# Causal attention of one stage, computed four heads at once by products over 32 rows

## The chip, the cores and the metric

One NeuronCore of a Trainium2 chip runs the whole program. The metric is the device time of one execution in microseconds (us). Engines are called by their names in the profile: PE is TensorE's matmul part and PEld its weight loads, DVE is VectorE, ACT is ScalarE, POOL is GpSimd.

## What is computed

The program is a small tower of layers over x of shape 8 x 373 x 64 (batches, tokens, features). The change is in one of them, a feed-forward layer that holds a causal attention with four heads and, for each head, four experts that have queries of their own and share the head's keys and values:

```
sx = einsum('bsh,ndh->bnsd', x, hl_w) + hl_b          # 4 heads of 16 features
pad = sx == 0
q = einsum('bnsd,neod->bneso', sx, wq)                # 4 experts per head
k = einsum('bnsd,nod->bnso', sx, wk)
v = einsum('bnsd,nod->bnso', sx, wv)
scores = einsum('bnesd,bntd->bnest', q, k) * d ** 0.5 + causal
att = softmax(scores, axis=-1)
qkv = einsum('bnest,bntd->bnesd', att, v)
qkv = where(pad[:, :, None], 0.0, qkv)
```

Everything is float32. Batches are independent here.

## The kernel before

A stage of the program is a block in which each engine has a loop of its own, and semaphores tie the loops together. The next stage starts when all engines have left the block. The stage with the change stands between the layer norm `f1_ln` and the gating stage `g1`; in the trace its tiles have names that begin with `f_`.

The helper `attention` (line 907) builds it with a Python list of steps. The four heads lie at partitions 0, 32, 64 and 96 of the tile `q_t`, 16 rows each. The key tile `k_t` holds four copies of the keys, each with zeros outside its own head's 32 rows, so a product over all 128 rows gives one head's scores. A *unit* is one head with one expert; a batch has 16 units and the stage eight batches, 128 units. Each unit has three steps, one for each tile of 128 queries (the last has 117). Step `qt` sees only keys up to its own tile: 128, 256 or 373 of them.

For each step PE computes scores (line 953) and adds the causal mask to the last 128 columns by a second product in bfloat16 (line 956), DVE takes the row maximum (line 1034), ACT computes exp(score - maximum) (line 1007), PE transposes the probabilities tile by tile (line 964), DVE (even steps, line 1056) or ACT (odd steps, line 1021) copies them out of PSUM, and PE multiplies them with the values (line 975; 17 columns, the last one a column of ones that gives the row sum). After a head's four experts DVE divides by the sums (lines 1212 and 1213) and zeroes padded entries (line 1215).

Ahead of each batch's units comes its preparation, which is not overlapped with them: transposes of the input (line 985), the head projections (lines 1173 and 1175), four query projections (line 1180), keys (line 1181) and values (line 1183), with copies by DVE and ACT between them.

On PE the order around the middle of a batch is written by hand: scores of step i+2, transposes of step i, products of step i-1:

```
                    for i in range(steps):
                        if i + 2 < steps:
                            scores(c, i + 2)
                        turn(c, i)
                        if i > 0:
                            products(c, i - 1)
```

A float32 product is two passes on PE: the trace shows two weight loads and two matmuls for each. A transpose is one pass.

## Time and profile before

| | us |
|---|---|
| median of 3 runs | 2793.99 (2793.56 to 2795.13) |
| the profiled execution | 2801.02 |
| its span, first to last instruction | 2799.2 |
| the stage, from the end of the norm before to its last DVE instruction | 1179.4 to 1758.2 |
| PE busy in the window 1180 to 1760 | 535.2 |
| DVE busy there | 288.4 |
| ACT busy there | 270.5 |

The profile is of one execution. "Busy" for PE counts matmuls from their start to the end of their way through the array, so it overlaps between neighbours; for costs the distance between two starts is the better measure. The slices of the page show PE busy at 9 tenths all through the stage, a plateau that no other engine has there.

### The profile page before, as it was taken

To read this page: it belongs to the slowest core of one execution; us is meant where nothing else is said; L and a number is where in the kernel's file an instruction comes from. 1 tells how busy PE (TensorE), PEld (TensorE's weight loads), DVE (VectorE), ACT (ScalarE), POOL (GpSimd) and SP (SyncE) were. 2 spreads that over 40 slices of the span, in tenths; PEclk is the share of its full clock that TensorE was granted. 3 is DMA by queue.
4 is the path that set the end of the run, shared out by engine and by line. 5 is a ranking of instruction groups with operands and counts; after the bars stand their busy time and mean duration, and the time that the engine had idled before them with its cause. 6 is when DMAs were issued, how large, how long until landed. Compare 5 with 4: busy or idle time off the path is not lost. (4 is left out here: it accounts for less than half of the span.)

```text
span 2799.2 us, 35892 instructions
## 1 busy us (share of the span) xinstructions
PE 1992.1 (71%) x10124; PEld 1404.7 (50%) x10124; DVE 1781.6 (64%) x2828; ACT 1033.9 (37%) x1817; POOL 608.0 (22%) x513
## 2 busy tenths in 40 slices
PE   2727777636777555699999999424989987857277
PEld 1413334413443243477777777413656765645255
DVE  6689999479999866555544544466555555461445
ACT  1444454244444222244444444102433433321033
POOL 0058888128888400000000000000000000000000
PEclk9969999778999767899999999556999998877678
DMA  2025444004444210000000000000000000000000
GB/s 106 5 52 123 115 122 113 3 3 118 115 115 118 59 51 0 0 1 0 0 0 0 0 0 0 0 0 1 0 0 0 0 0 0 0 0 8 3 0 11
DMA packets 42745, 87.15 MB, mean 31 GB/s; under 512 B 8005, under 2 KB 25669, under 8 KB 42053
## 3 DMA queue, kind: packets, MB, share of 16 engines
q1 hardware_dynamic: 42693, 86.56, 12.0%
q8 instruction: 20, 0.33, 0.0%
q14 instruction: 32, 0.26, 0.0%
HBM read 84.24 MB, written 1.53 MB: 31 GB/s over the span
## 5 line engine op out<-in xcount | busy, mean ns | idle before, releaser
L730 DVE TENSOR_TENSOR_SCAN hidden<-keep,add_ps 128x746 f32<-128x746 f32 x256 | 423.1, 1692 | 2.0 <-ACT add_ps L703 1.3
L698 ACT ACTIVATE keep<-steps,decay 128x744 f32 x256 | 233.6, 916 | 237.3 <-DVE hidden L730 237.3
L1034 DVE TENSOR_REDUCE f_neg_max<-f_s_ps 128x1 f32<-128x128 f32 (+2 forms) x384 | 161.4, 420 | 189.6 <-PE f_s_ps L956 189.5
L953 PE MATMUL f_s_ps<-f_k,f_q 128*128 128x128 f32 (+2 forms) x768 | 263.5, 428 | 18.0 <-DVE f_values L1207 18.0
L657 PE MATMUL y_ps<-flipped,early_weights 128*128 128x512 f32 (+3 forms) x512 | 193.0, 500 | 64.8 <-POOL flipped L782 64.8
L953 PE MATMUL a_s_ps<-a_k,a_q 128*128 128x373 f32 x432 | 196.5, 551 | 49.7 <-DVE a_values L1458 43.2
L1007 ACT ACTIVATE f_probs<-f_s_ps,f_neg_max 128x128 f32<-128x128 f32 (+2 forms) x384 | 180.4, 470 | 126.4 <-DVE f_neg_max L1034 116.4
L782 POOL TENSOR_TENSOR flipped<-hidden,c_all 128x746 f32<-128x746 f32 x128 | 209.5, 1637 | 51.0 <-DVE hidden L730 50.8
L975 PEld LDWEIGHTS f_o_ps<-f_values,f_turned 128*128 128x128 f32 x1536 | 203.8, 193 | 5.3 <-ACT f_turned L1021 2.9
L1034 DVE TENSOR_REDUCE a_neg_max<-a_s_ps 128x1 f32<-128x373 f32 x216 | 117.9, 546 | 135.5 <-PE a_s_ps L953 134.9
L975 PE MATMUL f_o_ps<-f_values,f_turned 128*128 128x17 f32 x1536 | 201.0, 245 | 3.0 <-ACT f_turned L1021 2.1
L1007 ACT ACTIVATE a_probs<-a_s_ps,a_neg_max 128x373 f32<-128x373 f32 x216 | 123.2, 571 | 138.5 <-DVE a_neg_max L1034 138.0
L657 PEld LDWEIGHTS y_ps<-flipped,early_weights 128*128 128x128 f32 x512 | 87.8, 189 | 168.4 <-POOL flipped L782 128.4
L975 PE MATMUL a_o_ps<-a_values,a_turned 128*128 128x65 f32 x1296 | 170.4, 268 | 0.1
L975 PEld LDWEIGHTS a_o_ps<-a_values,a_turned 128*128 128x128 f32 x1296 | 161.6, 192 | 1.7
L964 PE MATMUL f_t_ps<-early_weights,f_probs 128*128 128x128 f32 x768 | 151.6, 279 | 1.2 <-ACT f_probs L1007 1.2
L634 PE MATMUL b_ps<-bc_parts,spread 128*128 (+1 forms) x256 | 65.8, 340 | 110.3 <-DVEq L708 97.6
L718 DVE TENSOR_TENSOR add_ps<-drive,b_ps 128x746 f32<-128x746 f32 x128 | 117.8, 921 | 22.4 <-PE b_ps L634 22.4
L953 PEld LDWEIGHTS f_s_ps<-f_k,f_q 128*128 128x128 f32 x768 | 120.4, 198 | 21.0 <-issue 19.1
L1564 PEld LDWEIGHTS m_y_ps<-late_weights,m_hidden 128*128 128x128 f32 x768 | 102.7, 194 | 43.2 <-ACT m_hidden L1575 17.6
L1551 PE MATMUL m_h_ps<-flipped,late_weights 128*128 x256 | 111.2, 534 | 17.4 <-ACTq L1570 17.4
L772 POOL TENSOR_TENSOR add_half<-drive,b_half 128x373 f32<-128x373 f32 x128 | 117.5, 918 | 8.0 <-DMA b_half<-bc_rows 8.0
(350 smaller groups left out, 3756.9 us busy)
## 6 DMA issues: line engine op xcount, KB each, us to landing
c_all<-bc_rows SPq DMA_DIRECT2D x128, 373.0 KB, 3.5
b_half<-bc_rows SPq DMA_DIRECT2D x128, 186.5 KB, 4.0
late_weights<-w SPq DMA_DIRECT2D x1, 3441.0 KB, 10.8
early_weights<-w SPq DMA_DIRECT2D x1, 2165.5 KB, 19.2
rows<-r SPq DMA_DIRECT2D x1, 2128.0 KB, 13.2
x_sb<-x SPq DMA_DIRECT2D x1, 1544.0 KB, 6.4
sel_f<-sel SPq DMA_DIRECT2D x1, 1024.0 KB, 14.8
a_in_line<-a_o SPq DMA_DIRECT2D x64, 11.7 KB
```

Source lines behind the costliest of these rows:

```text
L657: mm = pe.matmul(y_ps[:, h * wide + lo:h * wide + hi], ident, seen[u % 8][:, lo:hi], start=False, stop=(n == NS - 1), skip_group_check=True)
L698: act.activation(both(keep[u % 2])[:, :, 1:T], of_pair(steps, h, c)[:, :, 1:T], ACT.Exp, scale=decay[:, 1, h * NS + n:h * NS + n + 1]).the ...
L718: ins = dve.tensor_tensor(both(add_ps[:, 0:wide]), of_pair(drive, 0, c), b_ps[:, :, 0:T], ALU.mult)
L730: dve.tensor_tensor_scan(hidden[u % 2], keep[u % 2], add_ps[:, h * wide:(h + 1) * wide], 0.0, ALU.mult, ALU.add)\
L772: pool.tensor_tensor(add_half[:, :], of_pair(drive, 1, c)[:, 1, :], b_half[:, n % 2, :], ALU.mult).then_inc(half_made.sem, 1)
L782: pool.tensor_tensor(seen[u % 8], hidden[u % 2], c_all[(u // 2) % 2], ALU.mult).then_inc(seen_ready.sem, 1)
L953: mm = pe.matmul(s_ps[:, i % 3, 0:w], q_of(u, qt), k_of(u, w), start=True, stop=not causal)
L964: mm = pe.transpose(t_ps[:, i % 2, kt * P:(kt + 1) * P], probs[:, i % 3, kt * P:(kt + 1) * P], ident)
L975: mm = pe.matmul(o_ps[:, (u // group) % 2, o:o + width], turned[:, i % 2, kt * P:(kt + 1) * P], v_of(u, kt), start=(kt == 0), stop=(kt == ...
L1007: act.activation(probs[:, i % 3, 0:w], s_ps[:, i % 3, 0:w], ACT.Exp, bias=neg_max[:, i % 3:i % 3 + 1])\
L1034: dve.tensor_reduce(neg_max[:, i % 3:i % 3 + 1], s_ps[:, i % 3, 0:score_width(i % NT)], AX.X, ALU.max, negate=True)\
L1551: pe.matmul(h_ps[:, i % slots, 0:TP], W(f"{name}_w1", e * EH, (e + 1) * EH), pairs(flipped)[:, c, s, PADL:PADL + TP], start=True, stop=Tru ...
```

## The change

The stage no longer uses `attention`; it has loops of its own. What follows is what they do.

- The four heads of one expert are computed together. Such a set is called a *quad* here: 32 of them (8 batches x 4 experts), each the work of four units. The loop runs over pairs of batches, eight quads a turn, and the last turn is written out apart.
- Scores are products over 32 rows: one head's rows of `q_t` against the same rows of `k_t`, written to a PSUM bank of its own, four heads one after the other on PE (`scores`, line 1295 of the changed file). `k_t` has one copy of the keys.
- The mask is added by bfloat16 products of the same shape, 32 rows each: four for every head and tile, with 32 moving columns each (line 1299).
- The scores serve only for the maxima. DVE writes the negated maximum of each query into `tops`, PE transposes that tile (`top_rows`, line 1307), DVE adds it to the queries (`shift`, line 1468) in a row in which the keys hold a one (`k_one`). A second set of products, keys as stationary operand and shifted queries as moving one, gives score minus maximum with keys on the partitions (`shifted`, line 1352), with masks again (line 1358). ACT takes exp of two heads at a time. The probabilities need no transpose.
- The values are the stationary operand of the product with the probabilities (`products`, line 1374): 32 columns for each head, written to 32 partitions of one bank; the moving operand has 373, 245 and 117 columns. The result is copied by DVE and transposed back (`turn`, line 1312). This product runs one quad later than its exp.
- The preparation of a batch is cut into six pieces, and each is put behind a key tile of the quads of the batch before (`ahead`), in two of the same four PSUM banks that `shifted` uses. ACT copies all of them out.
- DVE divides into `weighted`; POOL does the last multiplication with `present`.
- PSUM of `s_ps` is four banks taken in turn: a product waits until the bank's last content, four places earlier, has been read. `r_ps` is two pairs of banks in turn.
- The second weights tensor gets 1,057 more columns for the masks, 541 KB in its one load.

```diff
+MR = 32
...
+                quads, lead = 2 * LE, 18
+                head_sets = ((0, 1, 2, 3),)
+                in_order = [n for heads in head_sets for n in heads]
...
+                q_t = [sb(f"f1_q{k}", [P, LE, TP], F32, ctx) for k in range(2)]
+                k_t = [sb(f"f1_k{k}", [P, MR // 32, TP], F32, ctx) for k in range(2)]
+                values = [sb(f"f1_values{k}", [P, NT, LH, 32], F32, ctx) for k in range(2)]
+                present = [sb(f"f1_present{k}", [P, NT, LH, LD], F32, ctx) for k in range(2)]
+                tops = [sb(f"f1_tops{k}", [P, NT, P], F32, ctx) for k in range(2)]
+                q_shifted = [sb(f"f1_q_shifted{k}", [P, TP], F32, ctx) for k in range(2)]
+                probs = [[sb(f"f1_probs{k}_{kt}", [P, LH, T - kt * P], F32, ctx) for kt in range(NT)] for k in range(2)]
+                sums_t = [sb(f"f1_sums_t{k}", [P, TP], F32, ctx) for k in range(2)]
+                inverse = [sb(f"f1_inverse{k}", [P, NT, LH], F32, ctx) for k in range(2)]
+                weighted = [sb(f"f1_weighted{k}", [P, NT, LH, LD], F32, ctx) for k in range(2)]
+                later_keys = sb("f1_later_keys", [P, P // MR, P], BF16, ctx)
...
+                def columns_of(n):
+                    return slice(32 * n, 32 * n + 32)
...
+                    pool.tensor_copy(tile[:, :, :], normed[:, 0, :, :]).then_inc(staged, 1)
+                    pool.tensor_copy(later_keys[:, :, :].rearrange("p j k -> p (j k)"), W("later_keys")).then_inc(masks_ready, 1)
+                    pool.tensor_copy(sooner_queries[:, :, :].rearrange("p j q -> p (j q)"), W("sooner_queries")).then_inc(masks_ready, 1)
...
+                    def scores(s, e, qt, at, free):
+                        m, w, lo = TK[qt], min((qt + 1) * P, T), qt * P
+                        for heads in head_sets:
+                            for n in heads:
+                                k = at + in_order.index(n)
+                                if free(k) is not None:
+                                    pe.wait_ge(s_drained, free(k))
+                                pe.matmul(s_ps[0:m, slot(k), 0:w], q_t[s][rows_of(n), e, lo:lo + m], k_t[s][rows_of(n), own_keys(n), 0:w], start=True, stop=True)
+                            for j in range(P // MR):
+                                c0, c1 = MR * j, min(MR * (j + 1), m)
+                                for n in heads:
+                                    mm = pe.matmul(s_ps[0:m, slot(at + in_order.index(n)), lo + c0:lo + c1], sooner_queries[rows_of(n), j, 0:m],
+                                                   ident_r[rows_of(n), 0:c1 - c0], start=False, stop=True, skip_group_check=True)
+                                    if j == P // MR - 1:
+                                        mm.then_inc(s_filled, 1)
+
+                    def top_rows(g, k, wait):
+                        pe.wait_ge(s_drained, wait)
+                        for j in range(NT):
+                            mm = pe.transpose(s_ps[:, slot(k), j * P:(j + 1) * P], tops[g][:, j, :], ident)
+                        mm.then_inc(s_filled, 1)
+
+                    def turn(g, k):
+                        for j in range(NT):
+                            mm = pe.transpose(s_ps[:, slot(k), j * P:(j + 1) * P], sums_t[g][:, j * P:(j + 1) * P], ident)
+                        mm.then_inc(s_filled, 1)
+
...
+                        def shifted(i, kt):
+                            s, m, w = i // LE, TK[kt], T - kt * P
+                            if kt == 0:
+                                pe.wait_ge(s_drained, s_at(c, last, i - 1, "top"))
+                            for heads in head_sets:
+                                places = {n: (order_r[(i, kt, in_order.index(n) // 2)], in_order.index(n) % 2) for n in heads}
+                                for n in heads:
+                                    k, of_two = places[n]
+                                    if of_two == 0:
+                                        pe.wait_ge(r_drained, r_free(k))
+                                    pe.matmul(r_ps[0:m, 2 * (k % 2) + of_two, 0:w], k_t[s][rows_of(n), own_keys(n), kt * P:kt * P + m],
+                                              q_shifted[i % 2][rows_of(n), kt * P:T], start=True, stop=True)
+                                for j in range(P // MR):
+                                    c0, c1 = MR * j, min(MR * (j + 1), m)
+                                    for n in heads:
+                                        k, of_two = places[n]
+                                        mm = pe.matmul(r_ps[0:m, 2 * (k % 2) + of_two, c0:c1], later_keys[rows_of(n), j, 0:m], ident_r[rows_of(n), 0:c1 - c0],
+                                                       start=False, stop=True, skip_group_check=True)
+                                        if j == P // MR - 1 and of_two == 1:
+                                            mm.then_inc(r_filled, 1)
...
+                        def products(i, k):
+                            s = i // LE % 2
+                            pe.wait_ge(s_drained, s_free(k))
+                            pe.wait_ge(r_drained, r_before(c, last, i))
+                            for kt in range(NT):
+                                for n in range(LH):
+                                    mm = pe.matmul(s_ps[columns_of(n), slot(k), kt * P:T], values[s][0:TK[kt], kt, n, :], probs[i % 2][kt][0:TK[kt], n, :],
+                                                   start=(kt == 0), stop=(kt == NT - 1), skip_group_check=True)
+                            mm.then_inc(s_filled, 1)
...
+                        for i in range(quads + last):
+                            now, then = i + 1, i + 2
+                            if (i, "top") in order_s:
+                                scores(now // LE % 2, now % LE, 1, order_s[(i, "s", 1, 0)], s_free)
+                            if i < quads:
+                                shifted(i, 0)
+                            if (i, "top") in order_s:
+                                scores(now // LE % 2, now % LE, 2, order_s[(i, "s", 2, 0)], s_free)
+                            products(i - 1, order_s[(i, "product")])
+                            if i < quads:
+                                shifted(i, 1)
+                            if (i, "top") in order_s:
+                                top_rows(now % 2, order_s[(i, "top")], s_at(c, last, i, "s", 2, LH - 1))
+                            pe.wait_ge(s_drained, s_at(c, last, i, "product"))
+                            turn((i - 1) % 2, order_s[(i, "turn")])
+                            if i < quads:
+                                shifted(i, 2)
+                            if (i, "s", 0, 0) in order_s:
+                                scores(then // LE % 2, then % LE, 0, order_s[(i, "s", 0, 0)], s_free)
...
+                                for p in range(2):
+                                    bank, n = 2 * (order_r[(i, kt, p)] % 2), in_order[2 * p]
+                                    step = in_order[2 * p + 1] - n
+                                    act.wait_ge(r_filled, r_at(c, last, i, kt, p))
+                                    act.activation(probs[i % 2][kt][0:m, n:n + step + 1:step, :], r_ps[0:m, bank:bank + 2, 0:w], ACT.Exp).then_inc(r_drained, 1)
+                                for name, e, after in ahead:
+                                    if (s, name) in order_r and (i % LE, kt) == (e, after):
+                                        act.wait_ge(r_filled, r_at(c, last, s, name))
+                                        take(name, 2 * (order_r[(s, name)] % 2), 1 - s, pairs(inputs_tok)[:, c + s, 1 - s, :, :])
...
+                    def maximum(g, at, qt, k, filled):
+                        m, w, col = TK[qt], min((qt + 1) * P, T), 32 * in_order[at] + LD
+                        dve.wait_ge(s_filled, filled)
+                        dve.tensor_reduce(tops[g][0:m, qt, col:col + 1], s_ps[0:m, slot(k), 0:w], AX.X, ALU.max, negate=True).then_inc(s_drained, 1)
+
+                    def shift(g, s, e, k, filled):
+                        dve.wait_ge(s_filled, filled)
+                        dve.tensor_tensor(q_shifted[g][:, :], q_t[s][:, e, :], s_ps[:, slot(k), 0:TP], ALU.add).then_inc(s_drained, 1)
...
+                        for i in range(quads + last):
+                            now, then = i + 1, i + 2
+                            if (i, "top") in order_s:
+                                for qt in (1, 2):
+                                    for n in range(LH):
+                                        maximum(now % 2, n, qt, order_s[(i, "s", qt, n)], s_at(c, last, i, "s", qt, n))
+                            dve.wait_ge(s_filled, s_at(c, last, i, "product"))
+                            dve.tensor_copy(sums_t[(i - 1) % 2][:, 0:T], s_ps[:, slot(order_s[(i, "product")]), 0:T]).then_inc(s_drained, 1)
+                            if (i, "top") in order_s:
+                                shift(now % 2, now // LE % 2, now % LE, order_s[(i, "top")], s_at(c, last, i, "top"))
+                            if i % LE == 2 and not (last and i >= LE):
...
+                            o = s_ps[:, slot(order_s[(i, "turn")]), 0:TP].rearrange("p (j n d) -> p j n d", n=LH, d=32)
+                            dve.wait_ge(s_filled, s_at(c, last, i, "turn"))
+                            chain.link(dve.reciprocal(inverse[(i - 1) % 2][:, :, :], o[:, :, :, LD]))
+                            dve.wait_ge(answered, quads * c + max(i, 1))
+                            dve.tensor_tensor(weighted[(i - 1) % 2][:, :, :, :], o[:, :, :, 0:LD],
+                                              inverse[(i - 1) % 2][:, :, :].unsqueeze(3).broadcast_to([P, NT, LH, LD]), ALU.mult).then_inc(s_drained, 1)
+                            if (i, "s", 0, 0) in order_s:
+                                for n in range(LH):
+                                    maximum(then % 2, n, 0, order_s[(i, "s", 0, n)], s_at(c, last, i, "s", 0, n))
```

The order on PE, in the first turn of the loop. Before, the steps of one unit (`f_s_ps` scores, `f_t_ps` transposed probabilities, `f_o_ps` products with values):

```order
L953 MATMUL f_s_ps<-f_k,f_q 128x373
L956 MATMUL f_s_ps<-causal_bf,ident_bf 128x117
L960 REGISTER_ALU
L964 MATMUL f_t_ps<-early_weights,f_probs 128x128
L972 REGISTER_ALU
L975 MATMUL f_o_ps<-f_values,f_turned 128x17 x3
L953 MATMUL f_s_ps<-f_k,f_q 128x128
L956 MATMUL f_s_ps<-causal_bf,ident_bf 128x128
```

Now, on PE at the third query tile of a quad (`f_r_ps` holds the shifted scores; the two rows of line 1299 are the masks of all four heads):

```order
L1295 MATMUL f_s_ps<-f_k,f_q 117x373
L1299 MATMUL f_s_ps<-f_ident_r,f_sooner_queries 117x32 x12
L1299 MATMUL f_s_ps<-f_ident_r,f_sooner_queries 117x21 x4
L1370 REGISTER_ALU
L1374 MATMUL f_s_ps<-f_probs_0,f_values 32x373 x4
L1374 MATMUL f_s_ps<-f_probs_1,f_values 32x245 x4
L1374 MATMUL f_s_ps<-f_probs_2,f_values 32x117 x4
L1351 REGISTER_ALU
L1352 MATMUL f_r_ps<-f_q_shifted,f_k 128x245 x2
```

The products with the values have moved from 17 columns against 128 loaded ones to up to 373 columns against 32 loaded ones, and they stand directly behind the scores whose maxima DVE has yet to take.

On DVE, before, maxima alternate with the copies of transposed probabilities:

```order
L1056 COPY f_turned<-f_t_ps 128x384
L1033 REGISTER_ALU
L1034 TENSOR_REDUCE f_neg_max<-f_s_ps 128x1
L1033 REGISTER_ALU
L1034 TENSOR_REDUCE f_neg_max<-f_s_ps 128x1
L1056 COPY f_turned<-f_t_ps 128x256
```

Now, on DVE at the same place, the maxima of four heads come in a row, and the copies are gone but for one for each quad:

```order
L1464 TENSOR_REDUCE f_tops<-f_s_ps 117x1
L1494 REGISTER_ALU
L1495 COPY f_sums_t<-f_s_ps 128x373
L1467 REGISTER_ALU
L1468 TENSOR_TENSOR f_q_shifted<-f_q,f_s_ps 128x384
L1504 REGISTER_ALU
L1505 RECIPROCAL f_inverse<-f_s_ps 128x12
L68 ISA
L1506 REGISTER_ALU
L1507 TENSOR_TENSOR f_weighted<-f_s_ps,f_inverse 128x192
```

The copies for each step have left DVE; the addition to the queries and one copy for a quad have come.

## Rows read from the trace of the kernel before

**Rows 1.** Page: span; engines' busy time, share, instructions; slices of PE and clock.

```profile
span 2799.2 us, 35892 instructions
...
PE   2727777636777555699999999424989987857277
...
PEclk9969999778999767899999999556999998877678
```

**Rows 2.** Windows: length, busy PE, PEld, DVE, ACT, POOL, clock, DMA, GB/s.

```profile
1180.00:1760.00 580.00, 535.23 (x3673) 436.39 (x3674) 288.36 (x724) 270.46 (x624) 4.35 (x10) 0.92 0.00 0
```

```profile
1256.00:1269.70 13.70, 9.15 (x32) 5.96 (x32) 4.21 (x9) 3.70 (x6) 0.35 (x1) 0.75 0.00 0
```

**Rows 3.** Timeline at the stage's start and end: start, duration, instruction, idle before.

```profile
1177.64 1.76 DVE L270 TENSOR_TENSOR normed<-normed,stat 128x1536 f32<-128x1536 f32 x1
...
1180.27 1.34 DVE L1167 MEMSET f_k<- 128x1536 f32 x1 [0.87 <-PEq L244]
```

```profile
1757.84 0.36 DVE L1215 TENSOR_TENSOR f_answers<-f_weighted,f_present 128x192 f32 x1
```

**Rows 4.** Waits in the stage: who for whom, total us, times, longest.

```profile
DVE f_neg_max L1034 <- PE f_s_ps L956: 189.5, 352, 1.5
ACT f_probs L1007 <- DVE f_neg_max L1034: 116.4, 198, 1.5
```

**Rows 5.** Timeline of one unit on PE in the middle of a batch.

```profile
1208.68 0.47 PE L953 MATMUL f_s_ps<-f_k,f_q 128*128 128x128 f32 x2
...
1208.99 0.22 PE L956 MATMUL f_s_ps<-causal_bf,ident_bf 128*128 128x128 bf16 x1
...
1209.04 0.39 PE L964 MATMUL f_t_ps<-early_weights,f_probs 128*128 128x128 f32 x2
...
1210.32 0.52 PE L975 MATMUL f_o_ps<-f_values,f_turned 128*128 128x17 f32 x4
...
1211.56 0.74 PE L975 MATMUL f_o_ps<-f_values,f_turned 128*128 128x17 f32 x6
...
1212.15 0.47 PE L953 MATMUL f_s_ps<-f_k,f_q 128*128 128x128 f32 x2
```

**Rows 6.** Timeline of the preparation at full clock: two-pass products of 384 columns.

```profile
1265.38 0.81 PE L1180 MATMUL f_x_ps<-f_wide,late_weights 128*128 128x384 f32 x2
...
1266.02 0.81 PE L1181 MATMUL f_t_ps<-f_wide,late_weights 128*128 128x384 f32 x2
...
1266.67 0.78 PE L1183 MATMUL f_t_ps<-late_weights,f_wide 128*128 128x64 f32 x6
```

**Rows 7.** Timeline of PE in the program's first stage: short bfloat16 products.

```profile
12.71 2.48 PE L237 MATMUL conv_ps<-k_sign,x_sign 128*128 128x64 bf16 x18 [12.71 <-DVE x_sign L204]
```

**Rows 8.** Groups by shape: line, engine, names, shapes, count, busy us, mean ns, idle before.

```profile
L1034 DVE TENSOR_REDUCE f_neg_max<-f_s_ps 128x1 f32<-128x373 f32 x128 | 69.9, 546 | 89.7 <-PE f_s_ps L956 89.7
...
L1034 DVE TENSOR_REDUCE f_neg_max<-f_s_ps 128x1 f32<-128x256 f32 x128 | 54.2, 424 | 45.4 <-PE f_s_ps L956 45.4
...
L1034 DVE TENSOR_REDUCE f_neg_max<-f_s_ps 128x1 f32<-128x128 f32 x128 | 37.3, 291 | 54.5 <-PE f_s_ps L956 54.5
...
L1056 DVE COPY f_turned<-f_t_ps 128x384 f32<-128x384 f32 x64 | 35.5, 555 | 0.4 <-PE f_t_ps L964 0.4
...
L1213 DVE TENSOR_TENSOR f_weighted<-f_o_ps,f_sums 128x192 f32<-128x192 f32 x32 | 11.4, 358 | 1.1
```

**Rows 9.** The same view, ACT's copies and exp, and an exp of 744 columns.

```profile
L1007 ACT ACTIVATE f_probs<-f_s_ps,f_neg_max 128x373 f32<-128x373 f32 x128 | 73.4, 574 | 58.2 <-DVE f_neg_max L1034 48.2 <-PE f_t_ps L964 2.0
...
L1021 ACT ACTIVATE f_turned<-f_t_ps 128x384 f32<-128x384 f32 x64 | 31.4, 490 | 41.3 <-PE f_t_ps L964 41.3
```

```profile
L698 ACT ACTIVATE keep<-steps,decay x256: 898/916/922, 181.7 to 941.3; 128x744 f32 x128
```

**Rows 10.** DMA: the second weights load, its issue, and its first reader.

```profile
late_weights<-w SPq DMA_DIRECT2D x1, 3441.0 KB, 10.8
```

```profile
982.27 0.33 SPq L807 DMA_DIRECT2D late_weights<-w  x1
```

```profile
1084.87 0.14 DVE L1080 RECIPROCAL a_inverse<-late_weights 64x1 f32<-64x1 f32 x1
```

**Rows 11.** Timeline: how DVE follows the mask product, and PE follows DVE.

```profile
1209.24 0.29 DVE L1034 TENSOR_REDUCE f_neg_max<-f_s_ps 128x1 f32<-128x128 f32 x1 [0.32 <-PE f_s_ps L956]
```

```profile
1269.22 0.35 DVE L1207 COPY f_values<-f_t_ps 128x192 f32<-128x192 f32 x1
...
1269.70 0.48 PE L953 MATMUL f_s_ps<-f_k,f_q 128*128 128x128 f32 x2 [2.26 <-DVE f_values L1207]
```

250 lines of the change are left out of this document (192 added, 58 removed).

## The prediction, made before the changed kernel was run

> **What bounds the kernel now.** I read the page first, for the slices: the stage with the change is the plateau of nines in PE's line, and no other engine has one there [rows 1]. Then the windows: of 580 us from 1180 to 1760 PE is busy for 535, DVE for 288, ACT for 271 [rows 2]. The waits say the same from the other side: DVE waited 189.5 us for PE's masked scores, and the largest waits are all for PE or end in a chain that starts at it [rows 4]. So PE's order sets the time. The stage runs from 1179.4 (the norm's last instruction, 1177.64 + 1.76) to 1758.2, or 578.8 us [rows 3].
>
> The timeline gives its period: from one unit's first score product at 1208.68 to the next one's at 1212.15 are 3.47 us [rows 5]. Sixteen units are 55.5 us of a batch's 578.8 / 8 = 72.3; the other 16.8 are the preparation and the emptying of the pipeline, where PE is busy for 9.15 of 13.7 us and its granted clock is 0.75, a mixture of its two levels, 1.2 and 2.4 GHz [rows 2]. For the four units that a quad replaces, the kernel now pays 13.9 + 16.8 / 4 = **18.1 us**; 32 quads make 579.
>
> **Prices.** At full clock a two-pass product of 384 columns takes 1266.02 - 1265.38 = 0.64 us [rows 6], 0.833 ns for a column and pass. Where columns are few, the load sets the pace: products of 17 columns go from 0.52 (four passes) to 0.74 us (six), 0.11 a pass [rows 5]. A one-pass transpose takes 0.11 as well. A bfloat16 product of 128 columns frees PE after 1209.04 - 1208.99 = 0.05 us, and shows its result 0.22 after its start, so some 0.17 is way through the array [rows 5].
>
> **The change on PE, for one quad.**
> - Removed: the four units of 3.47 us, with their twelve products against full 128 rows, 24 transposes of probabilities and 24 products with values (two passes each), and 4.2 us of uncovered preparation.
> - Added: scores of 128 + 256 + 373 = 757 columns, shifted scores of 373 + 245 + 117 = 735, values of 735. 2,227 columns, four heads, two passes, 0.833 ns: 14.84 us if PE did one at a time. They use 32 of its rows, or 32 of its columns, each. No row of this trace shows two such products side by side; bounds are 14.84 (none side by side) and 3.7 (four). A float32 product is two passes through the same rows, and in the timeline matmuls start in program order. The second pass of a head must wait for its first, but the next head's first pass needs other rows and may start with it. That gives two at a time: **7.4 us**.
> - Masks: 6 tiles x 4 heads x 4 = 96 bfloat16 products of 32 columns. Bounds: 0.014 each by columns (a quarter of 0.055) and 0.13 by the stream of 64-column bfloat16 products, (2.48 - 0.22) / 17 [rows 7], where a register instruction stands between any two. I take 0.03, near the 0.05 of the same stage: **2.9 us**.
> - Six transposes (tops and turn): **0.7**. The preparation: six products of 384 columns at 0.64, six of 64 at 0.11 a pass, three transposes, 5.5 us a batch, **1.4** a quad.
> Together 12.4 us.
>
> The TensorE page of the Trainium skill ("TensorE: Matmul & The Clock Gate", section "Wait — 56ns, not 53.3ns?") says that starts come no closer than about 25 ns however few the columns. By it the masks would be 2.4 us, an estimate, and the sum 11.9; no row here has a run of such short products.
>
> **What PE waits for in the new order.** (a) Scores of tile 0 and of tile 1 follow each other and share the four banks: the second set waits until DVE has taken the first's maxima at 0.291 each [rows 8], with 0.25 from product to DVE and about 0.1 back [rows 11]: 0.8 us. (b) The products with values stand right behind the scores of tile 2 and need the bank of head 0, so they wait for one maximum of 0.546 and both handovers: 0.8. Shifted scores of the same quad, and all that follows on PE, queue behind them. (c) Each of the six pieces of preparation needs a pair of banks whose exp has just been started, 0.5 to 0.9 us each with a handover of 0.3; some 5.4 us a batch, half of which I take to fall together with (a) and (b): 0.7. (d) PE goes from 32-row to 32-column products to whole-array transposes and back, four times a quad, and to the preparation and back, three times on average. Nothing here shows the price; it lies between 0 and one way through the array, 0.17, and I take 1.0 for all. Together 3.3 us, so a quad is **15.7 us**.
>
> The page "TensorEngine Tiling (Array Packing)" of the Trainium skill, section "Key Properties", speaks against this change at (d): changing the tiling mode drains the engine. By it the upper end of (d) holds, 7 x 0.17 = 1.2 us, an estimate that leaves the quad at 15.9. No row here shows such a change.
>
> **The other engines.** DVE for a quad: maxima 4 x (0.291 + 0.424 + 0.546) = 5.0, one copy 0.56, the addition to the queries about as much, reciprocal and division 0.6: 6.8 us [rows 8], well under 15.7. ACT: three pairs of exp; one over 744 columns is 0.916, one over 373 0.574 [rows 9], so about 4.1, with ACT's copies 4.9. POOL has one short multiplication. All three are covered by PE. If PE were as fast as packing allows, DVE would be next.
>
> **Start and end.** The stage begins with DVE's fills: 6,400 columns at 1.34 us for 1,536 [rows 3], 5.6 us, while POOL casts the masks. Then come six pieces of preparation in a chain of PE and ACT, 5.5 + 3.4 us and handovers, some of it at half clock: 14. The first scores of quad 0 go at DVE's pace: 7. After the last quad another product, copy and turn: 3. Together 30 us that nothing hides.
>
> The weights load grows from 3,441 to 3,982 KB. It is issued at 982.3, lands after 10.8 us, and is first read at 1084.9 [rows 10]: at the same rate 1.7 us more, hidden behind a norm with 90 us to spare.
>
> **Sum.** 32 x 15.7 + 30 = 532 us against 578.8: -47. The profiled execution took 2801.0 (span 2799.2), 7 more than the median of 2794.0; the stage's part of that is small, so I take the difference off the median: **2747 us**. The forecast's own range is a quad of 14.2 (masks at 0.025, free changes of shape, no overlap lost) to 17.6 (weight loads of the short products not hidden, +1.0, and all of (c)): 2699 to 2808. The break-even is a quad of 17.15 us.
>
> **Rivals.**
> 1. *Nothing runs side by side.* Row products then cost 14.84 us, not 7.4; PE waits a little less for DVE (-0.5). A quad is 22.6, the stage 753, the time **2968**, slower. It decides from a packing of less than 14.84 / 8.9 = 1.7. For it: the trace has no packed product. Against: the four heads have rows and banks of their own and stand next to each other in the order.
> 2. *Four at a time.* 3.7 us; a quad is 12.0, the time **2629**. It needs the passes of one head not to hold back the next head's. For it: nothing in the way of different banks and rows; against: starts in program order. The Trainium skill ("TensorE: Matmul & The Clock Gate", "Measured speedup vs the span model") gives 3.07 times for four 32-row products of 512 columns. Worked with that, the row products would be 4.8 us and the time 2664, an estimate; the trace has no such product to hold against it.
> 3. *The masks cost what the 64-column stream shows*, 0.13 each: 9.6 us more a quad, **3055**. It turns the sign from 0.045 each. For it: every one is a weight load and a matmul, 3,072 pairs that were 384. Against: the 0.05 in the same stage.
> 4. *The clock.* If the new waits made PE idle enough for 1.2 GHz in most of the stage, as in the preparation now, PE's part would nearly double: over 3000. The waits are under 1 us each, so I give it little.
>
> **Chances.** Forecast 0.56, of which 0.05 is slower and 0.03 within 0.2%; four at a time or near it 0.19; nothing side by side, or little, 0.16; masks 0.06; clock 0.03. Faster by over 0.2% (about what a measurement can tell from no change): 0.48 + 0.19, with 0.02 of the cases of partial packing, 0.69. Within it 0.03, slower 0.28. The range of 8 in 10 runs from 2600 (nearly all of rival 2) to 2860 (a packing of 1.3); it leaves out the full slow cases and the very fast one. Both signs are in it; the likeliest case's own range is 2699 to 2808.
>
> **What the profile would show.** Two at a time: starts of score products alternate between one pass length and almost nothing, and a set of four 373-column products lasts near 1.6 us. Rival 1: near 2.5. Rival 2: near 0.8. Masks: 16 of them in 0.5 us, or 2. Waits (a) and (b): PE's idle time before lines 1295 and 1374 released by DVE's maxima, 26 us each in all. (d): gaps at each change of shape with no releaser. A stage under 500 or over 600 us would mean that packing or masks are mis-sized.

## The result, and the profile after

| | before | after |
|---|---|---|
| median on the same chip, us | 2794.56 (2793.56 to 2795.71) | **2689.99** (2680.19 to 2698.20) |
| ratio, 95% interval | | 0.9624 (0.9591 to 0.9658) |
| span of the profiled execution | 2799.2 | 2678.2 |
| the stage | 1179.4 to 1758.2: 578.8 | 1177.8 to 1639.6: 461.8 |
| granted clock, whole span | 0.849 | 0.827 |

The change makes the kernel 105 us faster; the forecast was 47. 2690 lies within the range of 8 in 10 (2600 to 2860), but under the forecast's own range of 2699 to 2808, and above the 2629 of rival 2. The stage lost 117 of the 121 us by which the spans differ, 70 more than forecast. The page of the changed kernel, to hold against [rows 1]: span, busy time of PE and DVE, then the slices of PE and of its clock.

```profile
span 2678.2 us, 38418 instructions
...
PE 1827.4 (68%) x12266; PEld 1223.2 (46%) x12266; DVE 1688.3 (63%) x2642; ACT 898.3 (34%) x1444; POOL 628.4 (23%) x548
...
PE   2827777563777726658888888218888886957187
...
PEclk9959999786999957867797887558999997977578
```

The plateau of eight nines has become one of seven eights, and the clock's line under it shows sevens and eights, and one 9, where it had nines. Windows of the changed kernel: the stage up to its first set of products with values, then up to its last, then three quads (length; busy PE, PEld, DVE, ACT, POOL; clock; DMA; GB/s). They answer to [rows 2].

```profile
1177.80:1222.25 44.45, 27.42 (x204) 18.29 (x204) 14.12 (x40) 6.97 (x11) 1.97 (x5) 0.50 0.00 1
1222.25:1636.27 414.02, 345.21 (x5584) 237.62 (x5584) 179.62 (x497) 127.47 (x240) 20.10 (x37) 0.83 0.01 2
```

```profile
1236.45:1250.98 14.53, 11.43 (x189) 7.92 (x189) 5.81 (x17) 5.21 (x9) 0.59 (x1) 1.00 0.01 3
1292.55:1311.79 19.24, 16.13 (x188) 10.34 (x189) 5.80 (x17) 5.10 (x9) 0.60 (x1) 0.68 0.01 2
1367.18:1376.71 9.53, 8.53 (x174) 6.53 (x175) 5.98 (x18) 3.14 (x6) 0.88 (x2) 1.00 0.01 2
```

From the first set of products with values to the last are 32 periods of 12.94 us, where I forecast 15.7. The second and third lines of the lower fence are the same work at two clocks: a quad with two pieces of preparation behind it takes 14.5 us where the clock is full and 19.2 where it is not. A quad without preparation takes 9.5 us at full clock. Before, the window over the stage had a clock of 0.92 [rows 2]; now the loop has 0.83, and the 44 us ahead of it 0.50.

Timeline of the changed kernel on PE, around one set of products with values:

```profile
1350.95 0.90 PE L1295 MATMUL f_s_ps<-f_k,f_q 32*117 32x373 f32 x8
1351.68 0.35 PE L1299 MATMUL f_s_ps<-f_ident_r,f_sooner_queries 32*117 32x32 bf16 x16
1352.65 1.45 PE L1374 MATMUL f_s_ps<-f_probs,f_values 128*32 128x373 f32 x24 [0.62 <-DVE f_tops L1464]
1354.03 0.70 PE L1352 MATMUL f_r_ps<-f_q_shifted,f_k 32*128 32x245 f32 x8
1354.55 0.27 PE L1358 MATMUL f_r_ps<-f_ident_r,f_later_keys 32*128 32x32 bf16 x16
```

The four score products of 373 columns, eight passes, take 1351.68 - 1350.95 = **0.73 us**. By the 0.833 ns a column and pass of [rows 6] they would be 2.49 one at a time, so this is 3.4 times as fast. The values' 24 passes take 1354.03 - 1352.65 = 1.38 us against 4.90. The starts of the eight passes, from the trace's records, say how:

```
L1295, starts in us: 1350.953 .960 .967 .973 | 1351.362 .368 .376 .382   then L1299: 1351.676 .682 .689 .696
```

The program has head 0's two passes first, then head 1's. The records do not name the head, but the weight loads of the first four starts are the ones that wait for a semaphore, as only a head's first pass does. So PE starts the first passes of all four heads within 20 ns, and their second passes together 0.39 us later. A second pass that waits for its first does not hold back the passes of the next heads.

This is the best case, with all four banks free. In a quad without preparation, at full clock, the sets that follow DVE's maxima are drawn out:

```profile
1371.81 0.89 DVE L1464 TENSOR_REDUCE f_tops<-f_s_ps 128x1 f32<-128x128 f32 x4 [0.68 <-PE f_s_ps L1299]
...
1372.15 1.07 PE L1295 MATMUL f_s_ps<-f_k,f_q 32*128 32x256 f32 x6 [0.40 <-DVE f_tops L1464]
...
1372.87 0.37 PE L1295 MATMUL f_s_ps<-f_k,f_q 32*128 32x256 f32 x1
...
1373.07 0.37 PE L1295 MATMUL f_s_ps<-f_k,f_q 32*128 32x256 f32 x1
...
1373.59 1.42 DVE L1464 TENSOR_REDUCE f_tops<-f_s_ps 128x1 f32<-128x256 f32 x4 [0.90 <-PE f_s_ps L1299]
...
1374.12 0.55 PE L1295 MATMUL f_s_ps<-f_k,f_q 32*117 32x373 f32 x1
...
1374.39 1.23 PE L1295 MATMUL f_s_ps<-f_k,f_q 32*117 32x373 f32 x5
...
1375.14 0.47 PE L1295 MATMUL f_s_ps<-f_k,f_q 32*117 32x373 f32 x1
...
1375.47 0.47 PE L1295 MATMUL f_s_ps<-f_k,f_q 32*117 32x373 f32 x1
```

The banks come back one by one, a maximum apart, so the set of 373 columns goes from 1374.12 to its last pass at 1375.47 and lasts 1.35 + 0.31 = 1.66 us, and the set of 256 columns 0.92 + 0.21 = 1.13.

The Trainium skill ("TensorE: Matmul & The Clock Gate", section "Measured speedup vs the span model") has 3.07 times for four 32-row products of 512 columns; this trace has 3.4 times at 373 columns in float32 in the best case. The same page of the Trainium skill, section "The mechanism", says that matmuls keep the program's order in start and end; the records above show passes that start out of it between strips, and the measurement decides.

Waits in the stage of the changed kernel (who for whom: us in total, times, longest), which answer to [rows 4]:

```profile
DVE f_tops L1464 <- PE f_s_ps L1299: 185.1, 96, 18.3
...
PE f_s_ps L1374 <- DVE f_tops L1464: 18.8, 31, 0.6
...
PE f_s_ps L1295 <- DVE f_tops L1464: 13.1, 31, 0.5
...
PE f_s_ps L1295 <- issue: 7.1, 2, 4.0
```

DVE still waits for PE far more than PE for it. The last line is new to the forecast: at each of the two places where the loop goes back to its start, PE stands for 3 to 4 us and waits for nothing that the profile shows.

### The profile page after: what moved, and what is told of

It is laid out like the page before. It is cut to its first block and busy times, and to the rows that moved or that the text cites. A ratio compares the mean times of both kernels' runs of the same rounds, so it can differ in the third digit from the quotient of the medians.

```text
span 2678.2 us, 38418 instructions
## 1 busy us (share of the span) xinstructions
PE 1827.4 (68%) x12266; PEld 1223.2 (46%) x12266; DVE 1688.3 (63%) x2642; ACT 898.3 (34%) x1444; POOL 628.4 (23%) x548
## 5 line engine op out<-in xcount | busy, mean ns | idle before, releaser
L1464 DVE TENSOR_REDUCE f_tops<-f_s_ps 128x1 f32<-128x256 f32 (+2 forms) x384 | 134.6, 413 | 185.1 <-PE f_s_ps L1299 185.1
L1435 ACT ACTIVATE f_probs<-f_r_ps 128x746 f32<-128x746 f32 (+2 forms) x192 | 100.8, 577 | 256.6 <-PE f_r_ps L1358 256.6
L1295 PE MATMUL f_s_ps<-f_k,f_q 32*128 32x128 f32 (+2 forms) x768 | 111.3, 495 | 20.6 <-DVE f_tops L1464 13.1
L943 POOL COPY a_tile<-normed 128x192 f32 x16 | 5.7, 368 | 506.7 <-PE a_x_ps L987 330.8
L1257 POOL TENSOR_TENSOR f_answers<-f_weighted,f_present 128x192 f32 (+1 forms) x32 | 19.0, 593 | 432.8 <-DVE f_weighted L1507 432.8
L966 PEld LDWEIGHTS a_t_ps<-early_weights,a_probs 128*128 128x128 f32 x648 | 86.1, 147 | 62.1 <-issue 40.7
L659 PE MATMUL y_ps<-normed,early_weights 128*128 128x512 f32 (+3 forms) x256 | 95.7, 496 | 27.2 <-POOL normed L784 27.2
## 6 DMA issues: line engine op xcount, KB each, us to landing
late_weights<-w SPq DMA_DIRECT2D x1, 3969.5 KB, 12.3
a_in_line<-a_o SPq DMA_DIRECT2D x64, 11.7 KB
```

Of the source, the lines that this page charges most:

```text
L659: mm = pe.matmul(y_ps[:, h * wide + lo:h * wide + hi], ident, seen[u % 8][:, lo:hi], start=False, stop=(n == NS - 1), skip_group_check=True)
L1464: dve.tensor_reduce(tops[g][0:m, qt, col:col + 1], s_ps[0:m, slot(k), 0:w], AX.X, ALU.max, negate=True).then_inc(s_drained, 1)
```

## Experiments

**Theory A**: neighbours in the order on different strips of the array run beside each other, four at a time. **Clock theory**: part of that gain is given back, since TensorE falls to 1.2 GHz in parts of the loop. Every median stands beside runs of the kernel before on the same chip (2794.6 to 2795.9). "Loop" is the granted clock in a window over the stage's loop.

| kernel | us | loop |
|---|---|---|
| after | 2690.0 | 0.83 |
| one head at a time | 3203.9 (one run) | 0.54 |
| two heads at a time | 2718.1 (one run) | 0.78 |
| without masks | 2578.6 | 0.96 |
| masks over the whole array | 2659.5 | 0.96 |
| values head by head | 2732.3 | 0.91 |
| values in the same quad | 2749.2 | 0.75 |
| values after the second tile's shifted scores | 2646.3 | 0.89 |
| idle products over the whole array | 2644.0 | 0.96 |
| idle products, two heads at a time | 2679.0 | 0.93 |
| idle products on 32 rows | 2669.6 | 0.88 |
| whole masks and idle products, start too | 2650.7 | 0.97 |
| values later and idle products, start too | **2628.4** | 0.96 |

### The order of the heads

```diff
-                head_sets = ((0, 1, 2, 3),)
+                head_sets = ((0,), (1,), (2,), (3,))
```

> Edit to the changed kernel: in the 32-row products each head's product and its masks are issued before the next head's, so neighbours in the order use the same rows. Theory A (neighbours that use different rows of the array run side by side, so the order alone decides): row products cost 2 x 4 x (0.107 + 0.213 + 0.311) + about as much = 9.9 us a quad instead of about 2.6, masks some 0.2 a head more; 6 to 9 us a quad, 2860 to 2960 us. Rival B (the queue finds them whatever the order): within 20 us of 2690.

3203.9 us, from one run. The same products, in another order, cost 514 us. At full clock the shifted scores of the second tile with their masks, from their first start to that of the next step, take 2.27 us here and 0.72 in the changed kernel, so it is the order that packs them. It is over my number for theory A because the clock fell as well. A window over this kernel's loop:

```profile
1220.00:2160.00 940.00, 935.56 (x5670) 565.49 (x5668) 207.73 (x502) 139.74 (x243) 19.97 (x37) 0.54 0.00 1
```

A quad without preparation takes 28.5 us here at half clock. With pairs of heads, below, such a quad takes 17.0 at half clock and 9.5 at full. By that ratio this one would be 15.9 at full clock, 6.4 more than in the changed kernel, or some 205 us in 32 (an estimate). So more than half of the 514 us is the clock.

Heads in pairs:

```diff
-                head_sets = ((0, 1, 2, 3),)
+                head_sets = ((0, 1), (2, 3))
```

> Edit to the changed kernel: heads 0 and 1 with their masks, then heads 2 and 3. Theory A (packing follows the number of different row strips next to each other in the order): row products twice those of four at once, +2.5 us, masks +0.7, less some waiting for VectorE: +60 to +110 us, 2750 to 2800. Rival C (two at a time is all that is ever packed, and the forecast's two passes were over-priced otherwise): within 15 us of 2690.

2718.1 us, from one run, 32 under the lower end for A. Windows of this kernel: a quad at full clock, and a stretch near the end.

```profile
1590.00:1655.00 65.00, 65.00 (x652) 40.41 (x650) 23.55 (x60) 13.16 (x22) 2.04 (x4) 0.50 0.01 1
1404.41:1413.91 9.50, 9.50 (x178) 6.79 (x175) 6.04 (x18) 3.32 (x6) 0.88 (x2) 1.00 0.01 2
```

At full clock a quad takes 9.50 us here too, as with four heads, and over the four kinds of quad, with and without preparation, the mean is 11.7 us in both. With pairs the profile shows no gap on PE (9.50 busy of 9.50), and no wait for the banks; with four PE does the work faster, but its banks come back at the pace of DVE's maxima, as the drawn-out sets above show, and it waits (8.53 busy of 9.53). So theory A holds for the products (the shifted scores of the second tile with masks: 1.24 us with pairs, 0.72 with four), and going from two to four gains nothing on the path at full clock. What is left of the 28 us is clock, 0.78 against 0.83, in a single run. The upper line shows something else: 65 us in which PE was busy throughout, at half clock. In the kernel with one head at a time it was so for 936 of 940 us at 0.54. The clock is low here without PE standing.

### The values head by head

```diff
-                            for kt in range(NT):
-                                for n in range(LH):
+                            for n in range(LH):
+                                for kt in range(NT):
```

> The changed kernel with the twelve products with values of a group in the order head by head (three key tiles of one head behind each other) rather than key tile by key tile. The work is the same. Theory A (products run beside each other only where neighbours in the order lie on different rows or columns of the array): the 24 passes of a group stretch from 1.4 us towards the 4.9 us that they take one at a time, some 3.5 us in each of 32 groups: 2800, more if the clock falls. Rival (TensorE looks further ahead than the next product, or the columns are free of the order): within 15 us of 2690.

2732.3 us, 42 over the changed kernel: theory A's direction, but 110 were expected. A quad without preparation goes from 9.5 to 11.5 us at full clock, 32 x 1.95 = 62 us, and the loop's clock rose from 0.83 to 0.91, which gives the rest back. The set in this kernel's timeline:

```profile
1261.25 3.40 PE L1374 MATMUL f_s_ps<-f_probs,f_values 128*32 128x373 f32 x24 [0.62 <-DVE f_tops L1464]
1264.58 0.70 PE L1352 MATMUL f_r_ps<-f_q_shifted,f_k 32*128 32x245 f32 x8
```

3.33 us from start to start, against 1.38, and not the 4.90 of one at a time. The records of starts give the reason (the number of columns tells which tile a pass belongs to):

```
us       1261.247 .584 | .897  1262.104 | 1262.311 .415 |           head 0: 373 373 245 245 117 117 columns
us                       .903  1262.241 |                 .554 ...  head 1:         373 373         245
```

Head 1 starts its first pass 6 ns behind the third of head 0, ahead of three passes that stand before it in the program. In this order, too, PE goes past passes that wait, but here two heads run side by side and not four. What limits it is not shown.

### The masks

All mask products inside the tiles left out (their `stop` and signals moved to the scores), and, apart, one bfloat16 product of the whole array for each head and tile, as the kernel before has it, in place of four over 32 rows:

```diff
-                            for j in range(P // MR):
-                                c0, c1 = MR * j, min(MR * (j + 1), m)
-                                for n in heads:
-                                    mm = pe.matmul(..., lo + c0:lo + c1], sooner_queries[rows_of(n), j, 0:m], ident_r[rows_of(n), 0:c1 - c0], ...)
+                            for n in heads:
+                                pe.matmul(..., lo:lo + m], ident_bf[:, 0:m], causal_bf[:, 0:m], ...)
```

> Leaves out all causal masks inside the tiles (96 products a quad), nothing else. If four masks side by side take about 0.05 us, as in the changed kernel's timeline, they cost 24 x 0.05 = 1.2 us a quad: -38 us, some 2650. If each costs the 0.03 of the forecast: 2.9 us, -92, some 2600. If they lie in the shadow of waits anyway: within 10 us of 2690.

> Edit to the changed kernel: each of the 16 mask products of a set becomes one product of 128 columns over all 128 rows per head, as in the kernel before, so the array changes its shape twice for each set. Columns alone: 4 x 0.055 = 0.22 us for a set against 0.2 now, no difference (2690 within 10). If each change of shape costs one way through the array, 0.17 us: 12 more changes a quad, +2 us, +65, some 2755.

Without masks 2578.6, 111 us less, more than either theory had: 2.4 us a quad at full clock (below) are 77 of them, and the rest goes with the clock. Whole masks 2659.5: 30 us faster than the changed kernel, though they change the array's shape twice for each tile. Windows over the loop, without masks first, then with whole masks:

```profile
1219.50:1536.90 317.40, 276.20 (x2623) 168.20 (x2624) 179.37 (x497) 130.51 (x240) 20.08 (x37) 0.96 0.00 1
```

```profile
1222.40:1615.50 393.10, 341.57 (x3367) 201.86 (x3368) 179.47 (x497) 127.43 (x240) 20.01 (x37) 0.96 0.01 2
```

Both run at 0.96. A quad without preparation at full clock takes 7.1 us without masks, 9.9 with whole ones and 9.5 in the changed kernel. So the 32-row masks cost 2.4 us, my term was 2.9, and they are cheaper than the whole ones as long as the clock is full. The loop of the changed kernel is longer than that with whole masks only by its clock.

The whole ones add 9.9 - 7.1 = 2.8 us for 24 products of some 0.06 and twelve changes of shape, so a change costs about 0.11, an estimate. The timeline with whole masks has one change by itself:

```profile
1408.16 0.70 PE L1348 MATMUL f_r_ps<-f_q_shifted,f_k 32*128 32x245 f32 x8
...
1408.79 0.40 PE L1352 MATMUL f_r_ps<-ident_bf,causal_bf 128*128 128x128 bf16 x4
```

From the first 32-row product to the first whole mask are 0.63 us. In the changed kernel, where the same eight passes are followed by 32-row masks, it is 1354.55 - 1354.03 = 0.52, so the change of shape costs 0.11 us here too. By the Trainium skill ("TensorEngine Tiling (Array Packing)", section "Key Properties") a change of mode drains the engine; the trace agrees in so far as each change costs time, 0.11 us.

### The clock

Sixteen bfloat16 products in each quad that nothing reads, 6 ahead of `scores(..., 1, ...)` and 10 ahead of `products`, where PE waits for DVE:

```diff
+                    def fill(count, bank):
+                        for _ in range(count):
+                            pe.matmul(bank, ident_bf[:, :], causal_bf[:, :], start=True, stop=True, skip_group_check=True)
...
+                                fill(6, r_ps[:, 2 * (order_r[(i, 0, 0)] % 2), 0:P])
                                 scores(now // LE % 2, now % LE, 1, order_s[(i, "s", 1, 0)], s_free)
...
+                                fill(10, r_ps[:, 2 * (order_r[(i, 1, 0)] % 2), 0:P])
                             products(i - 1, order_s[(i, "product")])
```

> The changed kernel with 16 idle bf16 products of the whole array (128x128, into a bank that is free, written over later) in each group: 6 ahead of the scores of the second tile, 10 ahead of the products with values, the two places where TensorE waits 0.4 and 0.6 us for VectorE. They compute nothing that is read. Clock theory (the falls to 1.2 GHz in the loop come behind stretches in which TensorE stands or works on a part of the array): the granted clock of the loop goes from 0.82 to over 0.92, as it stands with whole-array masks, and 20 to 45 us come off: 2645 to 2670. Rival (the level follows from something else): the clock stays at 0.82, and the 16 products, some 0.9 us against 1.0 us of waits, cost 0 to 28 us: 2690 to 2718.

2644.0 us, 46 less with more work, and the clock theory's numbers. The loop's window and one place in the timeline of this kernel:

```profile
1221.43:1596.39 374.96, 335.03 (x6074) 242.62 (x6074) 179.01 (x496) 127.74 (x240) 20.10 (x37) 0.96 0.01 3
```

```profile
1458.78 0.73 PE L1269 MATMUL f_r_ps<-causal_bf,ident_bf 128*128 128x128 bf16 x10
1459.44 1.45 PE L1378 MATMUL f_s_ps<-f_probs,f_values 128*32 128x373 f32 x24
```

Ten idle products fill the 0.6 us in which PE waited, and the products with values follow at once. The loop goes from 414.0 to 375.0 us, which is all of the 38 by which the spans differ. Quads at full clock are as they were: 9.5, 10.2 and 14.5 us by what preparation lies behind them (the fourth kind, 12.6 here, never ran wholly at full clock in the changed kernel). **So the 39 us are clock and not work.** The loop is still not at full clock all through (0.96), so the low clock had cost somewhat more than that.

Is it the gaps, or what the products in them use of the array? The same sixteen, on the first 32 rows (`ident_bf[0:32, :], causal_bf[0:32, :]`):

> The changed kernel with the same 16 idle bf16 products in each group at the same two places as the version that came to 2644, but each on the first 32 rows of the array rather than on all 128 (the same 128 columns of weights, the same 128 columns of result). Theory C1 (the clock falls because TensorE stands for short times, so any work in the gaps holds it): granted clock of the loop about 0.95, 2640 to 2655. Theory C2 (what a product uses of the array counts; products on a quarter of the rows hold the clock less well, as small masks did against whole ones, 0.82 and 0.94): clock at most 0.88, 2665 to 2705.

2669.6 us (2665.5 to 2674.6) and 0.88: C2's range, 20 of the 46 us. Ten of these products take 0.50 us at full clock from the first start to the last, and 0.51 over the whole array, so the same gaps are filled for the same time, but with a quarter of the rows the clock is held less well. With the kernels above, in which PE showed no gap and had half the clock, gaps alone are not the cause.

> The changed kernel with the scores of two heads at a time (instead of four), and with the same 16 idle whole-array products in each group that brought the changed kernel to 2644. Theory B (at the full clock two at a time is as fast as four at a time, since four only wait longer for the maxima of VectorE to give the four banks back: both have groups of 9.5 us where the clock is full): 2640 to 2660, so the 28 us between two and four heads (2718 and 2690) were clock. Rival (four at a time saves work on the path): 2670 or more.

2679.0 us. It lies in the rival's numbers, but does not decide. A quad at full clock takes 10.4 us here, 0.9 more than without idle products: with pairs there is no wait in which they could hide. 32 times 0.9 are 29 us, and 2679 less these is 2650, near the 2644 of four heads with the same idle products. The run shows, as the window of 9.50 us above does, that pairs leave no wait, and not that four heads save work on the path.

### Where the products with values stand

Put back into their own quad, behind the third tile of shifted scores (DVE's copy of the sums moves with them):

```diff
-                            products(i - 1, order_s[(i, "product")])
...
                                 shifted(i, 2)
+                                products(i, order_s[(i, "product")])
```

> The changed kernel with the products with values in their own group, directly behind the third tile of shifted scores, rather than a group later. Theory A: behind the second tile TensorE then has nothing to do until the four maxima of the third tile are done (2.1 us after the scores, of which 0.7 us of shifted scores cover a part: 1.4 us of wait), and it waits some 0.9 us for the last exponential; the wait of 0.6 us ahead of the products goes. That is 1.7 us a group, 55 us in 32: about 2745, with more if the clock falls in the longer waits. Rival (the lag brings nothing, since VectorE's work sets the group): within 15 us of 2690.

2749.2 us, 59 more where 55 were expected. Waits of this kernel:

```profile
PE f_s_ps L1307 <- DVE f_tops L1464: 27.1, 23, 1.4
...
PE f_s_ps L1374 <- ACT f_probs L1435: 13.1, 18, 0.8
```

Both waits that I had named are there, 1.2 and 0.7 us on the mean, and the lag of one quad covers them. But they come in 23 and 18 quads, not in 32, and make 40 us in place of the 18.8 at the products in the changed kernel: 21 more, not 55. The loop's clock fell from 0.83 to 0.75, and no run sets its part apart. So it is in part luck that 59 lies so near to 55.

The other way, one step further down:

```diff
-                            products(i - 1, order_s[(i, "product")])
                             if i < quads:
                                 shifted(i, 1)
+                            products(i - 1, order_s[(i, "product")])
```

> The changed kernel with the shifted scores of the second tile put ahead of the products with values. In the changed kernel TensorE waits 18.8 us in all (31 waits of 0.6) at these products for the first maximum to give its bank back. Theory A (TensorE is the path at this place): the shifted scores, 0.7 us, cover that wait; the sums are copied 0.7 us later, and the transposes behind them wait some 0.2 more, so 0.4 us a group of four heads come off, 13 us in 32: 2677. Rival (the sequence of maxima on VectorE sets the group's length, and TensorE's wait only moves to the transposes): within 5 us of 2690.

2646.3 us (2643.3 to 2651.7): 44 less, where 13 were expected. At full clock a quad takes 8.9 us in place of 9.5, 0.6 where I had 0.4: 19 us. The clock of the loop went from 0.83 to 0.89, which I had left out; the other 25 us go with that, though no run sets them apart. The waits ahead of the products are gone, those ahead of the second tile's scores stay (first line), and PE waits for the copied sums instead, 0.2 each time:

```profile
PE f_s_ps L1295 <- DVE f_tops L1464: 11.6, 28, 0.4
...
PE f_s_ps L1312 <- DVE f_sums_t L1495: 7.1, 32, 0.7
```

### Together

> The version with one whole-array mask product per head (2659), with 14 idle whole-array products in each group at the two waits, and with 60 ahead of the stage's first product and 8 between the six first preparation pieces, where the clock stood at 0.50 for 42 us. Clock theory: the stage's first 42 us shorten by 10 to 20 us, and the loop, at 0.94, gains up to 10: 2635 to 2650. Rival (the level in the first part does not follow from TensorE's waits, the loop has nothing left): 2660 to 2680, as the idle products then only add.

2650.7 us, 9 less than without. The start's 42 us rose from 0.50 to 0.82 in clock, and the first set of products with values came at 1213.1 and not 1222.4. The loop stayed at 393 us; its clock had been at 0.96 already.

> The changed kernel with the shifted scores of the second tile ahead of the products with values (2646 alone), with idle whole-array products at two places of the group (6 ahead of the scores of the second tile, 4 ahead of the shifted scores of the second tile), and in the stage's first part (60 ahead of the first product, 8 between the preparation pieces). If the two gains are of different kinds (0.6 us a group of waiting; the clock of the loop from 0.88 to 0.95 and the start's clock): 2646 less some 25 for the clock and 9 for the start: 2610 to 2630. Rival (both only lifted the clock): 2640 to 2650.

**2628.4 us**, ratio to before 0.9399 (0.9383 to 0.9415): 62 us faster than the changed kernel, 166 than the kernel before. The two gains add up in part, as idle products that find no wait cost time: a quad at full clock takes 9.3 us, not 8.9.

## Why the forecast missed, point by point

- **What bounds the kernel**, and that the stage's length is PE's order: as forecast. DVE still waits 185 us for PE.
- **The row products, 7.4 us a quad: this step failed.** I let matmuls start in program order, so that no more than two heads would run side by side. The records show that four do, where their banks are free. At full clock the medians of the score sets are 0.34 us for 128 columns, 1.13 for 256 and 0.77 for 373, of the shifted sets 0.81 for 373, 0.54 for 245 and 0.76 for 117, and the values take 1.38: 5.7 us in all (6.6 in a quad without preparation, where the score set of 373 takes 1.66). "What the profile would show" had 1.6 us for the set of 373 columns if two ran at a time, and 0.8 if four: it was 0.73. Rival 2, which had a chance of 0.19, names the mechanism. Its 3.7 us was too little, and its quad of 12.0 came near the measured one at full clock, (9.5 + 10.2 + 12.6 + 14.5) / 4 = 11.7 us. Of the 4.0 us between 15.7 and 11.7 this term is 1.7, and (a), (b) and the masks are 1.1. The rest I put down to terms that the sum adds and that run beside each other, masks beside the next scores above all; no run sets that part apart.
- **And two at a time would have been enough for the gain.** With heads in pairs the quad takes the same 9.5 us at full clock. My sum has 13.6 without preparation, and it fails there too: it adds waits (a) and (b), 1.6 us, that pairs don't have; it prices the values at two at a time, 2.45, where they run at 1.38 in both; and it lets the next pair's products wait for the masks of the last, beside which they start.
- **Masks, 2.9 us: 2.4 measured at full clock.** Rival 3 (0.13 each) was out: 16 show 0.27 or 0.35 us to the end of the last.
- **Preparation, 1.4 + 0.7 for (c):** 2.2 us, (0.7 + 3.1 + 5.0) / 4 from the four kinds of quad.
- **(a) and (b), 0.8 each:** 13.1 / 31 = 0.4 and 18.8 / 31 = 0.6.
- **(d), 1.0 us for seven changes:** 0.11 each, measured on the change to whole masks, would be 0.8, so the size stands for changes of that kind.
- **Transposes, 0.7:** 0.8. **Weights load:** 3969.5 KB in 12.3 us, hidden. **DVE for a quad, 6.8 us:** 5.98 busy in a quad of 9.5.
- **The clock, rival 4, was weighed as all or nothing.** It came in part: at least 39 us in the loop. My reason for giving it 0.03, that the waits are under 1 us each, does not hold.
- **Start and end, 30 us:** 44.45 before the first set of products with values and 3.3 after the last, 48. All of the first part is at half clock; with idle products it was 9 us shorter. DVE's fills took 7.1 us and the preparation 17.1; the 19.6 from the first scores on are what I had at 7, though they hold part of the loop's first turn too.
- **Left out:** the way back of the loop, which comes twice (the last turn is written out). With idle products the two quads that hold it took 16.0 and 15.1 us, and the same kind elsewhere 10.2: some 5 us each, falls of the clock included. "Issue" is 7.1 us of the two.

The sum again: 12.94 for 15.7 is 32 x 2.8 = 88 us, less 18 at the start and end, makes the 70 us that the stage is shorter than the 532 forecast. That the result lies only 9 us under the forecast's own range is luck: the row products saved more than I had, and the clock and the start took much of it back. With 11.7 us a quad and my 30 us for start and end the time would have been near 2620.

## What to carry to other kernels

Small float32 products on different 32-row or 32-column strips ran up to four at a time here where they were neighbours in the order and their banks were free (0.73 us for what would be 2.49). But ask whether the engine that empties the banks can follow: going from two to four only moved the wait. Read the granted clock of single periods, the same work at full and at half, and try work of the whole array, idle if need be, in the waits of PE (46 us here). Put a product that needs another engine's result behind the next independent one, which alone brought 44 us, some 19 of them waiting and the rest clock.

## What the runs showed that I had not expected

- Starts of passes leave the program's order between strips: first passes of four heads 7 ns apart, then the second passes; and a head's first pass 6 ns behind the third of the head ahead of it.
- PE was busy for 65 of 65 us and 936 of 940 and had 0.50 and 0.54 of its clock, with two heads and with one at a time. Idle products over 128 rows took the loop from 0.83 to 0.96, the same number over 32 rows to 0.88. What sets the level stays open; these runs show only that waits alone don't.
- The changed kernel scatters by 18 us (2680 to 2698), the one before by 2 beside it and by 10 over all its runs (2792.7 to 2802.7), and the version with idle products by 4.5 (2641.9 to 2646.4).
